# First layer norm in two halves: the first half scaled and projected ahead of the second half's statistics

### Which function is being tuned?

```python
h = jnp.maximum(_layernorm(x, axis=-1), 0.0)
x = x + _L0_gnn_ref(h, adj, ...)      # attention, then out-projection and a norm
# in _L0_gnn_ref, 4 heads of 32
q, k, v = h @ Wq.T + bq, h @ Wk.T + bk, h @ Wv.T + bv
scores = jnp.clip(q @ k.T / sqrt(32), -10, 10)
scores = jnp.where(adj == 0, -10, scores)
ctx = softmax(scores) @ v
# the three layers behind it
x = x + _L1_gnn_ref(...); x = x + _L2_gnn_ref(...); x = x + _L3_gnn_ref(...)
```

### What does the change do?

VectorE now scales the first half's four tiles ahead of the second half's statistics, and takes the k and v pieces, the second half's scaling and the first two edge tiles (the adjacency turned into clip bounds) in a new order. The second half's transposes leave the list ahead of the first scores and stand first in unit 0. GpSimd makes the first half's power in one instruction in place of two. TensorE runs 8 further warm-up transposes once the first tile's statistics are made, and 8 once the fourth tile's are.

```diff
--- before.py
+++ after.py
@@ -685,9 +685,9 @@
 
 
     def __init__(self):
-        self.pre = [("turn", 0, 0), ("q", 0, 0), ("k", 0, 0), ("turn", 1, 0), ("v", 0, 0)]
+        self.pre = [("turn", 0, 0), ("q", 0, 0), ("k", 0, 0), ("v", 0, 0)]
         self.at = [[] for _ in range(UNITS + 1)]
-        self.at[0] += [("k", 1, 0)]
+        self.at[0] += [("turn", 1, 0), ("k", 1, 0)]
         self.at[1] += [("v", 1, 0)]
         self.at[2] += [("setup", 0, 0)]
         self.at[3] += [("q", 1, 0)]
@@ -702,7 +702,7 @@
         order = self.pre + [j for a in self.at for j in a] + self.post
         self.index = {j: i for i, j in enumerate(order)}
 
-        first = [6, 0, 1, 7, 4]
+        first = [6, 0, 1, 4]
         self.banks = first + [6 + i % 2 for i in range(len(order) - len(first))]
 
     def bank(self, job):
@@ -899,8 +899,11 @@
     def tensor(self, pe):
         pe.wait_ge(self.w["ident_made"], 1)
 
-        for _ in range(3 * WARM):
-            pe.transpose(self.scores[:, 0, 0:P], self.w["ident"], self.w["ident"])
+        for made, count in ((0, 3 * WARM), (1, WARM), (HALF_TILES, WARM)):
+            if made:
+                pe.wait_ge(self.norm.stats_made, made)
+            for _ in range(count):
+                pe.transpose(self.scores[:, 0, 0:P], self.w["ident"], self.w["ident"])
         for j in self.jobs.pre:
             if j == ("q", 0, 0):
                 pe.wait_ge(self.w["first_here"], 16)
@@ -1071,15 +1074,17 @@
                                  in1=self.xb[:, t, :], op0=ALU.mult, op1=ALU.add).then_inc(self.x_out, 1)
 
     def vector(self, dve, next_norm):
-        for k in range(2):
-            self.norm.vector_statistics(dve, HALF_TILES * k, HALF_TILES * (k + 1))
-        for t in range(NT):
+        self.norm.vector_statistics(dve, 0, HALF_TILES)
+        for t in range(HALF_TILES):
             self.norm.vector_scale(dve, t)
-        for c in range(AHEAD):
-            self.vector_edge(dve, c)
+        self.norm.vector_statistics(dve, HALF_TILES, NT)
         dve.wait_ge(self.w["first_here"], 16)
-        for j in self.jobs.pre:
-            self.vector_job(dve, j)
+        self.vector_job(dve, ("k", 0, 0))
+        self.vector_edge(dve, 0)
+        self.vector_job(dve, ("v", 0, 0))
+        for t in range(HALF_TILES, NT):
+            self.norm.vector_scale(dve, t)
+        self.vector_edge(dve, 1)
         for p in range(2):
             self.vector_clip(dve, 0, p)
         for u in range(UNITS + 1):
@@ -1152,9 +1157,8 @@
         pool.affine_select(out=w["ident_t"][:], in_=w["ident_t"][:], compare_op=ALU.not_equal, fill=1.0, base=0,
                            pattern=[[-1, P]], channel_multiplier=1).then_inc(w["ident_made"], 1)
         pool.memset(self.hot[:, QC - 1:QC], 1.0).then_inc(self.hot_made, 1)
-        for t in range(0, HALF_TILES, 2):
-            self.norm.gpsimd_rstd(pool, w["minus_half"], t, t + 2)
-        self.norm.gpsimd_rstd(pool, w["minus_half"], HALF_TILES, NT)
+        for t in (0, HALF_TILES):
+            self.norm.gpsimd_rstd(pool, w["minus_half"], t, t + HALF_TILES)
         pool.memset(self.recT[:].rearrange("p a t n -> p (a t n)"), 0.0).then_inc(self.rec_cleared, 1)
         pool.wait_ge(w["ident_made"], 1)
         heads = w["ident"].rearrange("p (h s i) -> p h s i", h=HEADS, s=2)
```

### What does the profiler show before the change?

One profiled execution on the slowest core, in us unless ns is written; L12 is line 12 of the kernel. 1 busy time (PEld: TensorE's weight loads), 2 busy tenths in 40 slices (PEclk: granted clock), 3 DMA queues, 4 the chain that ended last, 5 costly groups with the idle time before them and its releaser, 6 DMA issues.

```text
span 289.8 us, 4279 instructions; the slowest of 8 cores (284.7 to 289.8 us)
## 1 busy us (share of the span) xinstructions
PE 233.3 (81%) x1502; PEld 168.5 (58%) x1502; DVE 195.4 (67%) x476; ACT 153.0 (53%) x267; POOL 62.5 (22%) x88
## 2 busy tenths in 40 slices
PE   5588979699686594869895889999599988849993
PEld 5244222222131483668794689987488877539883
DVE  1759778989969539698832899530394423298963
ACT  2145878679683003277773286735502222538893
POOL 3501901734403404004532004320000000000121
PEclk9599999889799659799996599999979999997998
DMA  5986520124100000000000000000000000000001
GB/s 124 316 302 165 187 88 2 47 62 132 53 2 1 1 0 0 2 0 2 1 1 0 2 0 2 0 1 2 0 0 0 2 0 0 0 2 1 19 20 36
DMA packets 4757, 11.43 MB, mean 39 GB/s; under 512 B 384, under 2 KB 2432, under 8 KB 4608
## 3 DMA queue, kind: packets, MB, share of 16 engines
q1 hardware_dynamic: 4736, 11.16, 13.0%
HBM read 10.63 MB, written 0.52 MB: 38 GB/s over the span
## 4 chain that ended last, share of the span: by engine, by line
PE 48%; DVE 21%; issue 15%; ACT 12%; DMA 1%; POOL 1%; SPq 1%; DVEq 0%; ACTq 0%; POOLq 0%
PE psum L637 10%; PE psum L386 6%; PE psum L871 6%; DVE gat_y L242 5%; DVE gat_t L258 5%; ACT att_wt L923 4%; PE psum L368 3%; PE psum L891 3%; PE psum L501 3%; PE psum L848 2%; PE psum L895 2%; PE psum L798 2%; PE psum L202 2%; PE psum L213 1%; PE psum L825 1%
## 5 line engine op out<-in xcount | busy, mean ns | idle before, releaser
L994 DVE SCALAR_TENSOR_TENSOR att_wt<-att_wt,clip_high 128x1024 f32<-128x1024 f32 x32 | 44.2, 1422 | 8.5 <-ACT att_wt L923 8.4
L923 ACT ACTIVATE att_wt<-psum,bounds 128x1024 f32<-128x1024 f32 x32 | 34.0, 1118 | 17.7 <-PE psum L871 17.7
L368 PE MATMUL psum<-ident,gat_pr 128*128 128x128 f32 x192 | 26.6, 283 | 10.7 <-ACT gat_pr L320 10.6
L637 PE MATMUL psum<-fc_H,clip_high 128*128 128x257 f32 x128 | 30.5, 395 | 3.4 <-DVE clip_high L535 3.4
L386 PE MATMUL psum<-gat_H,gat_prT 128*128 128x128 f32 x256 | 31.7, 277 | 0.1
L386 PEld LDWEIGHTS psum<-gat_H,gat_prT 128*128 128x128 f32 x256 | 29.9, 192 | 0.6 <-ACT gat_prT L327 0.3
L368 PEld LDWEIGHTS psum<-ident,gat_pr 128*128 128x128 f32 x192 | 21.7, 144 | 13.8 <-ACT gat_pr L320 13.8
L637 PEld LDWEIGHTS psum<-fc_H,clip_high 128*128 128x128 f32 x128 | 25.2, 199 | 7.5 <-issue 3.7
L124 POOL TENSOR_TENSOR ln_rstd<-ln_var_eps,minus_half 128x1 f32<-128x1 f32 (+2 forms) x22 | 19.4, 882 | 45.6 <-DVE ln_var_eps L111 45.6
L320 ACT ACTIVATE gat_pr<-gat_t,gat_shift 128x1024 f32<-128x1024 f32 x16 | 18.4, 1152 | 14.6 <-DVE gat_shift L262 8.4
L327 ACT ACTIVATE gat_prT<-psum 128x1024 f32<-128x1024 f32 x24 | 24.3, 1014 | 0.0
(11 more groups left out here) (153 smaller groups left out, 408.2 us busy)
## 6 DMA issues: line engine op xcount, KB each, us to landing
adj<-in_adjT SPq DMA_DIRECT2D x8, 512.0 KB, 7.9
adj<-in_adj SPq DMA_DIRECT2D x8, 512.0 KB, 3.8
later<-in_later SPq DMA_DIRECT2D x1, 1420.0 KB, 13.6
x<-in_x SPq DMA_DIRECT2D x2, 256.0 KB, 3.9
out_x<-x SPq DMA_DIRECT2D x4, 128.0 KB, 1.8
first<-in_first SPq DMA_DIRECT2D x1, 257.0 KB, 6.1
```

The source lines that it names most:

```text
L368: last = pe.transpose(self.turned(t)[:, j * P:(j + 1) * P], self.m["pr"][:, t % 3, j * P:(j + 1) * P], self.w["ident"])
L637: last = pe.matmul(self.acc(t), self.prT[:, j, t * P:(t + 1) * P], self.H[:, j, 1:W2 + 2], start=(j == 0), stop=(j == NT - 1))
L923: act.activation(self.wt[:, u % WT_RING, 2 * p:2 * p + 2, :], self.scores[:, 2 * p:2 * p + 2, :], ACT.Exp, bias=self.w["minus_clip"][:], s ...
L994: dve.scalar_tensor_tensor(out=wt, in0=wt, scalar=LOWEST_WEIGHT, in1=self.clip_high[:, c:c + 1, k * HALF:(k + 1) * HALF].broadcast_to([P, ...
```

### How long did it take before?

| | |
|---|---|
| time, median of 3 runs | 292.13 us (291.27 to 292.16) |
| profiled execution: its own time, span of its slowest core (core 5) | 291.58 us, 289.8 us |
| spans of the 8 cores | 284.7 to 289.8 us |
| mean granted TensorE clock of the cores, share of full speed | 0.918 to 0.943 |
| busy on core 5: TensorE, VectorE, ScalarE, GpSimd | 233.3, 195.4, 153.0, 62.5 us |
| the chain that ended last: TensorE, VectorE, issue, ScalarE | 48%, 21%, 15%, 12% |

### What was predicted before the run?

The start was taken as bound by one chain from first-half statistics to first scores, then the scores, exponential and clip loop; first scores 3.5 us sooner, second 1.8, about 1.9 reaching the end: 290.2 us, range 289.0 to 291.7.

### Did it help?

Change in run time: -0.4%.

| | before | after |
|---|---|---|
| time, median (6 runs each, together) | 291.82 us (291.27 to 292.16) | 290.55 us (290.36 to 290.78) |
| ratio to before, 95% interval | | 0.996 (0.9946 to 0.9973) |
| profiled execution: its own time, span of its slowest core | 291.58 us, 289.8 us (core 5) | 290.36 us, 288.6 us (core 1) |
| mean granted TensorE clock of the cores | 0.918 to 0.943 | 0.932 to 0.943 |
| busy on that core: TensorE, VectorE, ScalarE, GpSimd | 233.3, 195.4, 153.0, 62.5 us | 234.0, 194.7, 152.6, 60.2 us |

The kernel is faster by 1.27 us, 0.4%. Two executions, one of the kernel before (303.92 us) and one of the last kernel in the table of experiments (316.15 us), ran with the cores of one die at a lower granted clock, and every median, range and ratio here leaves them out. The start is where the change shows.

The account below looks back on a forecast made before the run.

Parts of the forecast that it names:

- the filled gap ahead of the first transposes: TensorE's start: sixteen further warm-ups keep the full clock, so transposes take 0.5 us, q and k 1.4.
- the removed wait: First scaling no longer waits for second-half statistics: first half scaled by about 8.1 us, transposes some 1.1 us sooner.
- First scores 3.5 us sooner: Start of attention: earlier transposes, full clock, and second-half transposes off the chain (about 0.6 us) bring first scores 3.5 us sooner.
- Warm-ups at 0.15 us each, ended by 8.5 us: TensorE before the first transposes: sixteen further warm-ups, estimated at about 0.15 us each, end at about 8.5 us.
- Second scores 1.8 us sooner, behind scaling, transposes, ReLU and k: Second scores, at 19.90 us before: scaling ends near 15.6, ReLU 16.9, k 18.1, so they start 1.8 us sooner.
- About 1.9 us reaches the end: Whole kernel: nothing after the start waits on a fixed time, so about 1.9 us of gain reaches the end.
- The strongest way to the other side: VectorE's queue holds second-half scaling until near 17.5 us, second scores no earlier than 19.90, lower clock later: 292.5 us.

Follow-up runs that it names:

- the last kernel in the table of experiments: The kernel before with sixteen further warm-ups and the first half's power in one GpSimd instruction, old order kept: 289.28 us, 0.9922 of before.

### Why was the prediction right, and which term was too large?

The forecast was 290.2 us, 1.9 below the 292.13 known then; measured were 290.55, 1.27 below the 291.82 of six executions. The direction was right, and so was one half of the mechanism, the filled gap ahead of the first transposes. The other half, the removed wait, brought the first scores forward but not the time, and the term for the second scores was too large.

**Main cause.** The kernel is faster because sixteen further warm-up transposes fill TensorE's idle time ahead of the first projections, and the granted clock no longer halves there: it is 1.00 from 8 to 12 us on all eight cores, where before it fell to about 0.50 on all eight. With these warm-ups alone, and the old order, the kernel took 289.31 us, 0.9923 of before; the whole change took 290.55, 0.996. So the warm-ups are worth about 2.2 us, and the new order, laid on top of them, gives about 1.1 of that back. Side by side on one chip it was 290.61 us for the whole change and 289.28 for the change without the new order.

**First scores 3.5 us sooner: right.** On core 5 they went from 16.52 to 13.02 us, on the mean of the eight cores from 16.41 to 13.12. On core 5 the transposes start 0.98 us sooner (1.1 forecast), they and their ReLU give 0.5 (0.5 for the transposes), q and k 1.7 (1.4), and the second half's transposes, now out of the chain, 0.4 (0.6). The first transposes took 0.60 us in place of 1.12, and q and k 1.95 in place of 3.69.

**Warm-ups at 0.15 us each, ended by 8.5 us: a little low.** On core 1 forty took 7.01 us, 0.175 each, and ended at 8.99 (5.89 to 7.52 us on the eight cores). There they held the transposes up: the scaled tiles were ready at 7.73.

**Second scores 1.8 us sooner, behind scaling, transposes, ReLU and k: the chain was right, its clock was not.** Scaling was priced at 1.71 us and took 1.10; it was forecast to end at 15.6 us and ended at 15.24 (core 1), the ReLU at 16.9 and ended at 16.98. But the sum priced k at the full clock, and saw no loss in the second scores themselves. The new order leaves TensorE waiting in that chain, first for the scaled second half (1.08 us idle), then for the ReLU behind the first exponentials (1.01 us), and on six of eight cores the granted clock fell to 0.50 for about 3 us. There k took 1.38 to 2.07 us in place of 1.12, the second scores 1.72 to 2.09 in place of 1.14, and the third scores started near 23 us; on the two cores that kept the clock, at 20.8 to 20.9, in part because these had also started sooner. The fall itself cost 1.2 to 1.65 us a core: from the first scores to the third it takes 9.50 to 9.94 us with it and 8.3 without. The second scores came 1.31 us sooner than before on the mean of the cores (18.48 against 19.79), not 1.8. With twelve idle transposes put into these two waits the clock held on all cores and the time was 289.39 us, 0.9926 of before. There the third scores started 1.91 us sooner than before on the mean of the cores (21.26 against 23.17), close to the 1.9 us of the forecast. In the change as it is they started 0.68 us sooner (22.49).

The Trainium skill, in "TensorE: Matmul & The Clock Gate", section "Part 1: The HAM clock gate (the "warmup" mystery)", says that the array's clock is gated to half or to full by how busy TensorE has lately been. The traces agree: whole stretches stand at 0.50 or 1.00, 1.2 or 2.4 GHz, and each fall shown here came after stretches in which TensorE had waited.

**About 1.9 us reaches the end: too large, for the same reason.** The time is that of the slowest core. The latest third scores moved from 24.35 to 23.18 us, 1.17, and the time by 1.27. That these two numbers lie so close isn't proof: from the third scores to the end the cores of one execution differ by some 3 us, with further falls of the clock that differ from core to core. The mean of all cores' spans, over all executions beside those of before in the same set, says more. It is 0.68 us shorter with the change timed again (286.89 against 287.57), 1.73 with the two waits filled by idle transposes and 1.58 with the warm-ups alone, and the third scores of their traced executions come 0.70, 1.91 and 1.97 us sooner than in the traced one of before. So most of what is won at the third scores does reach the end; what came out too small is what was won there.

**Not foreseen: behind the sixteen warm-ups the new order brings nothing, even where the clock holds.** With the two waits filled its time is that of the warm-ups alone (289.39 against 289.31 us). Its first scores start 1.2 us sooner than those of the seven cores that kept their clock with the warm-ups alone (12.97 against 14.15 us on the mean), and its second scores 0.35 later (17.88 against 17.53). In the old order the second scores wait for the first exponentials alone, and follow the first scores after 3.38 us; in the new one they wait for these, then for a ReLU of 0.6 us and a k of 1.1, and follow after 4.9. The lead is spent there.

**The strongest way to the other side** was that VectorE's rearranged queue holds the second half's scaling until 17.5 us. It did not come about: scaling ended at 15.24.

What stays open: which cores fall. In one execution of the change a core whose first scores started at 13.16 us kept its clock, and one at 12.67 lost it. The length of the two waits doesn't decide it either: cores with 1.22 and 0.87 us kept the clock, and cores with 1.08 and 1.01 or with 1.30 and 0.79 lost it. And the new order with the old 24 warm-ups took 291.12 us, 0.9988 with an interval of 0.9947 to 1.003; whether it alone is worth anything isn't settled. Its one traced execution was its shortest, 288.37 us: there the clock kept to 1.00 on seven cores through the start, with third scores at 20.44 us on their mean, 0.5 sooner than the seven such cores with the warm-ups alone (20.91).

### What carries over to other kernels?

When work is taken out from ahead of a step, look at what TensorE does in the freed time: a wait moved to another place can halve the clock there and take the gain back, so price the instructions behind a new wait at both clocks. A lead counts only at the point where the next chain joins: here the second scores, where 1.2 us of lead had turned into 0.35 us of delay. And cheap idle transposes in such waits are a quick test of whether the clock is what was lost.

### What did the runs show of the hardware?

Waits of about 1 us, two in a row with 0.6 us of transposes between them, were followed by half the clock on six of eight cores in each of two traced executions of the change; waits of much the same length (1.28 and 0.81 us, 1.22 and 0.87) on the two other cores were not, nor were those of 0.83 to 1.27 us on any of the eight cores with the new order and the old 24 warm-ups. On core 1 of the first the granted clock stayed down for about 3 us (0.62 in the stretch from 17 to 18 us, 0.50 to 20, 0.68 to 21) though TensorE was busy from 17.02 on. At half the clock the projection of 512 columns took up to 2.07 us in place of 1.12, and the eight instructions of a unit's scores up to 2.09 in place of 1.14.
